# Three of the six gather loads of each half of an exchange are issued by ScalarE instead of SyncE

**Profile.** The page is one execution under the profiler, slowest core; times in us unless marked ns, Lnnn a source line. Parts: engine busy times, 40 slices in busy tenths (PEclk is TensorE's granted clock), DMA queues, the critical chain, the costliest instruction groups (busy, mean ns, idle before and its releaser), DMA issues. The chain is left out here.

```text
span 5869.2 us, 65117 instructions
## 1 busy us (share of the span) xinstructions
PE 4248.6 (72%) x18192; PEld 2047.7 (35%) x18192; DVE 3972.2 (68%) x6552; ACT 2260.2 (39%) x3269; POOL 1690.2 (29%) x1275
## 2 busy tenths in 40 slices
PE   2577777777777777777777777777777776777877
PEld 0233324333243433324333243332434333243332
DVE  5576676767767576775766767677675767757655
ACT  2234434243443434433344342434424344332423
POOL 5342331323323142330423313233231423303200
PEclk9888778797887988888787897878979888887988
DMA  2110111101111101111101111011111111111011
GB/s 66 36 31 21 44 39 44 38 12 44 44 40 39 33 28 37 44 38 39 44 12 44 41 42 38 12 44 44 42 37 31 29 38 44 38 39 44 8 44 44
DMA packets 117068, 216.77 MB, mean 37 GB/s; under 512 B 15600, under 2 KB 87216, under 8 KB 104128
## 3 DMA queue, kind: packets, MB, share of 16 engines
q1 hardware_dynamic: 116672, 212.02, 12.9%
HBM read 118.11 MB, written 58.72 MB: 30 GB/s over the span
## 5 line engine op out<-in xcount | busy, mean ns | idle before, releaser
L1114 DVE TENSOR_REDUCE mx<-ps_u 128x2 f32<-128x1024 f32 (+3 forms) x1024 | 1004.9, 1017 | 305.9 <-PE ps_u L578 150.9
L836 ACT ACTIVATE wide<-ps_u 128x1024 f32<-128x1024 f32 (+3 forms) x1024 | 851.0, 863 | 595.1 <-PE ps_u L597 322.9
L1394 POOL TENSOR_TENSOR cs<-state,c_row 128x512 f32<-128x512 f32 x480 | 755.9, 1575 | 985.0 <-ACT c_row L767 811.6
L575 PE MATMUL ps_u<-qkT 96*128 96x512 bf16 (+3 forms) x2048 | 720.7, 436 | 306.8 <-DMA qkT<-scratch 234.6
L1007 DVE TENSOR_TENSOR_SCAN state<-decay,drive 128x512 f32<-128x512 f32 x512 | 673.0, 1345 | 133.9 <-POOL cs L1394 110.5
L1398 POOL TENSOR_TENSOR acc<-acc,cs 128x512 f32<-128x512 f32 x480 | 700.8, 1460 | 70.2 <-POOL cs L1394 64.4
L597 PE MATMUL ps_u<-qkT 99*128 99x512 bf16 (+3 forms) x2048 | 642.5, 395 | 89.1 <-DMA qkT<-m_rows 72.8
L618 PE MATMUL ps_o<-wide,v_strip 128*32 128x512 f32 (+3 forms) x4096 | 506.6, 570 | 20.8 <-ACT wide L836 10.5
L1373 POOL TENSOR_SCALAR ve<-mv 128x4 f32<-128x4 f32 x80 | 18.8, 235 | 1648.3 <-DVE mv L1018 1648.3
L575 PEld LDWEIGHTS ps_u<-qkT 96*128 96x128 bf16 x2048 | 208.4, 114 | 707.0 <-issue 299.3
L546 PE MATMUL ps_b<-bc_parts,pick 96*128 96x512 bf16 x512 | 230.2, 450 | 253.7 <-DVE drive L995 194.9
(11 more groups left out here) (197 smaller groups left out, 6534.5 us busy)
## 6 DMA issues: line engine op xcount, KB each, us to landing
qkT<-scratch SPq DMA_DIRECT2D x384, 256.0 KB, 5.0
scratch<-wide SPq DMA_DIRECT2D x128, 384.0 KB, 4.6
fT<-pv SPq DMA_DIRECT2D x128, 128.0 KB, 2.8
zt<-pv SPq DMA_DIRECT2D x128, 128.0 KB, 2.8
x_tok<-in_x SPq DMA_DIRECT2D x16, 512.0 KB, 3.6
out<-base SPq DMA_DIRECT2D x16, 512.0 KB, 3.0
qkT<-m_rows SPq DMA_DIRECT2D x384, 4.0 KB
w_exp<-in_w_exp SPq DMA_DIRECT2D x1, 2048.0 KB
```

The lines of the kernel that those rows point to most:

```text
L575: mm = pe.matmul(bank[:, j, 0:n], qT[0:KQK, h, qt * P:(qt + 1) * P], kT[0:KQK, h, 0:n], start=True, stop=bool(l))
L836: act.activation(prob[i % 2][:, u, :, 0:n], bank[:, :, 0:n], ACT.Exp, scale=QK_SCALE).then_inc(g.evac["main", "act"], 1)
L1114: dve.tensor_reduce(mx[:, qt, h:h + 2], bank[:, :, 0:n], AX.X, ALU.max).then_inc(g.evac["main", "dve"], 1)
L1394: pool.tensor_tensor(dst, state[half][:], c_row[n % 2][:], ALU.mult).then_inc(state_used, 1)
```

**Old kernel.**

| | before |
|---|---|
| time, median of 3 runs (range) | 5866.02 us (5856.14 to 5866.74) |
| the profiled execution's own time | 5870.97 us |
| its span in the profile | 5869.2 us |
| TensorE (PE) busy | 4248.6 us, 72% |
| VectorE (DVE) busy | 3972.2 us, 68% |
| ScalarE (ACT) busy | 2260.2 us, 39% |
| GpSimd (POOL) busy | 1690.2 us, 29% |
| DMA queue q1, share of 16 engines | 12.9%, 212.02 MB |
| loads `qkT<-scratch` | 384 of 256.0 KB, median 5.0 us from issue to landing |
| stores `scratch<-wide` | 128 of 384.0 KB, median 4.6 us |

**Reference program.**

```python
# first attention (_L0_ffn_ref); the second has biases and LoRA terms and no mask
q = (h @ wq.T).reshape(B, S, H, hd).transpose(0, 2, 1, 3)
k = (h @ wk.T).reshape(B, S, H, hd).transpose(0, 2, 1, 3)
v = (h @ wv.T).reshape(B, S, H, hd).transpose(0, 2, 1, 3)
scores = jnp.einsum('bhqd,bhkd->bhqk', q, k) / jnp.sqrt(jnp.float32(hd))
...
probs = jax.nn.softmax(scores, axis=-1)
attn = jnp.einsum('bhqk,bhkd->bhqd', probs, v)
```

**Modification.** A function `load_products` issues the loads of a list of products from a given engine. SyncE calls it for products 0, 2 and 4 of each half, at the place where it issued all six. ScalarE calls it for products 1, 3 and 5. It does so for half 0 and then for half 1, each behind a wait for the stores of that half, at a point of its program after the evictions of Q, K and (in the first attention) V and before the first eviction of maxima. The semaphores that TensorE waits on and their counts are the same.

```diff
+        def load_products(eng, half, products):
+
+            for j in products:
+                qp, kp = QPARTS[j], KPARTS[j]
+                eng.dma_start(qkT[j:KQK:NPROD, :, half * H // 2:(half + 1) * H // 2, :].rearrange("d n h t -> d n (h t)"),
+                              a["scratch"][half, qp:4 + kp:3 + kp - qp].rearrange("n (d h) t -> d n (h t)", d=HD)
+                              ).then_inc(qk_loaded[half], 16)
+
...
                     sp.wait_ge(qk_stored, at["stored"][half])
-                    for j, (qp, kp) in enumerate(zip(QPARTS, KPARTS)):
-                        sp.dma_start(qkT[j:KQK:NPROD, :, half * H // 2:(half + 1) * H // 2, :].rearrange("d n h t -> d n (h t)"),
-                                     a["scratch"][half, qp:4 + kp:3 + kp - qp].rearrange("n (d h) t -> d n (h t)", d=HD)
-                                     ).then_inc(qk_loaded[half], 16)
+                    load_products(sp, half, range(0, NPROD, 2))
...
                         act.activation(v_heads(t), bank[:, 0:D].rearrange("p (h d) -> p h d", d=HD),
                                        ACT.Copy).then_inc(g.evac["main", "act"], 1)
 
+                for half in range(KD):
+                    act.wait_ge(qk_stored, (seq * 8 + 4 * l + 2 * half + 2) * 16)
+                    load_products(act, half, range(1, NPROD, 2))
+
                 def maxima_out(gr):
```

**Effect.** About level: a run takes 0.38% more time than it did.

The changed kernel takes 5890.38 us, the median of 13 runs (5883.64 to 5900.99), beside 5867.99 us of 13 runs of the kernel before (5855.78 to 5890.77). The ratio is 1.0038, with a 95% interval of 1.0026 to 1.0051: slower by 22 us. The profiled execution took 5900.99 us, span 5899.2 us; it is the slowest of the 13, so the two traces stand 30 us apart where the medians stand 22 us apart.

A forecast was written before the change was run, and what follows sets the result against it. The prediction took the DMA engines to set the landing of half 0, for which TensorE waits. Filling their unfilled slices was to save 0.5 us in each of 32 exchanges, 16 us in all, giving 5851 us, range 5822 to 5878.

The forecast's parts named there:

- TensorE stands still until half 0 has landed: At each of 32 exchanges, TensorE and VectorE wait for half 0's six loads; TensorE 7.3 us each, 234.6 us over the kernel.
- issuing doesn't set the landing: Half 0's loads: DMA engines set the landing, 7.5 us for six loads at about 210 GB/s, against 3.87 us of issuing.
- slices of time in which the DMA engines weren't full would be filled by the second queue: During half 0's loads: earlier issuing fills 0.9 us of slices; half counted, 0.5 us for each exchange, 16 us in all.
- The rival: Half 1's stores, issued earlier by SyncE, take turns with ScalarE's loads: 0.9 us lost per exchange, 5895 us; slower's chance 0.19.
- almost in full: At TensorE's wait for half 0, 7.3 us in each of 32 exchanges: landing gains or losses reach the end almost in full.
- ScalarE has nothing to do meanwhile: Before the maxima, ScalarE is idle, so its own issuing and its wait for half 1 cost nothing.

**Why the prediction was wrong.**

The forecast was 5851 us, 15 us faster; the kernel became 22 us slower, 5890.38 against 5867.99 us. The main cause is split in two. The six loads of half 0 land 0.24 us later in each of 32 exchanges, 7.6 us in sum. The rest, 14 to 15 us, is TensorE's granted clock, which lies low for more of the two MLPs behind the second attention. The first part is read from the traces, and its origin is shown by a run. For the second there are three pieces of evidence:

- In the traces the clock falls behind one gap of 2.8 us in the sine MLP in 7 of 14 turns before and in 14 of 14 with the change, 30.7 and 75.1 us at the low level.
- With this gap filled by idle matmuls in both kernels, those falls are gone from both, and the difference between the kernels drops from 22 to 8.0 us (5867.67 against 5859.72 us).
- It isn't a matter of one trace. The mean clock of a run falls in one of two groups, which in the traces go with whether the stretch ahead of the first exchange is recorded at 0.69 or at 0.955. In the lower and the higher group the changed kernel has 0.821 and 0.834 (13 runs), the kernel before 0.826 and 0.839 (55 runs). With the gap filled they are 0.824 and 0.836 against 0.826 and 0.838.

The steps of the prediction, one by one:

- That TensorE stands still until half 0 has landed, 7.3 us for each exchange, was right: the wait is 242.2 us with the change, 234.6 before. VectorE stood still for a shorter part of it, 5.8 us ahead of the first maximum in the exchange read.
- That issuing doesn't set the landing was right. SyncE was done with its loads in 2 us instead of 3.9, and a single load took 5.6 to 6.5 us to land instead of 5.0. The Trainium skill says the same (DMA: Bandwidth & Descriptors, "Issuing engines are not separate DMA queues"): engines that issue at the same time share the 16 DMA engines and save only the time of issuing. The traces agree: the share of the engines' time is 12.9% on one queue and 9.2 + 3.7% on two.
- The step that failed first is a term of the sum: that slices of time in which the DMA engines weren't full would be filled by the second queue, worth 0.5 us for each exchange, 16 us in all. They were worth nothing. With the stores of half 1 held back until half 0 had landed, first load to first matmul was 9.38 us with two queues, and 9.37 us with one before the change. So those slices held no time that earlier issuing could gain.
- The rival, that the stores of half 1 come early on SyncE's queue and take turns with ScalarE's loads, was the true mechanism of the later landing, and was mis-sized. It costs 9.60 less 9.38, 0.22 us for each exchange, 7 us; the text gave it 1.1 us, half of what the stores need at 350 GB/s. Its total of 5895 us came near the measured 5890 by luck, as two thirds of the loss have another cause. The Trainium skill (DMA: Bandwidth & Descriptors, "Queues, rings and completion order") says that each DMA engine goes round between the queues packet by packet. The traces agree in so far as the stores share the engines' time with the loads: one takes 5.5 us to land with the change, 4.6 before, and 3.0 when held back. Why this costs the loads only 0.22 us isn't shown.
- The step that failed second: that what the landing gains or loses goes to the end "almost in full". By it 7.6 us later would have been 5876 us. The kernel lost three times that, because the loops of TensorE met the clock otherwise: of 14 stretches behind the second attention 7 ran at a granted clock of 0.96 in 94.6 or 94.7 us before, and none with the change, at the same count of instructions. The Trainium skill (TensorE: Matmul & The Clock Gate, "What's actually happening") says of the slow matmuls at a kernel's start that their number varies from run to run, because the chip's observation of activity runs free of the program. Here the turns of one loop differ in this way: the same gap of 2.8 us was followed by a fall of the clock in one stretch and not in another, as the clock had last risen some half a microsecond earlier or later (8.1 to 8.6 against 9.0 to 9.3 us into the stretch).
- That ScalarE has nothing to do meanwhile was right in so far as its part alone costs nothing: with only half 1 split the ratio is 0.999 (0.998 to 0.9999), with only half 0 split 0.9999 (0.9986 to 1.0012).

Open remains why the clock comes out lower only when both halves are split. Half 0 alone is nearly as late (305.0 us in sum, 307.3 with both), and a matmul of 0.2 us in the kernel before delays nearly as much; both left the clock about as it was (0.827 and 0.837 in the two groups), at 1.000 and 1.001 of the time. By one trace of each kernel, the stretches at 0.96 are 7 of 14 before, 6 each with the delay alone, half 0 alone and half 1 alone, and 0, 2 and 3 in the kernels with both halves split and the gap open: as changed, with the stores held back, and with the delay added. The sum of these stretches follows the count only in part: 1441.0 us before, 1463.3 as changed, 1449.5 and 1442.9 in the other two. The 8.0 us between the filled kernels rest on two ratios that are each good to about 0.12%, 7 us, so the split of the 22 us is no finer than that. And delaying the changed kernel by 0.2 us for each exchange made it 13 us slower, with the low clock now in the second attention, so the loss isn't tied to one gap.

**What to carry to other kernels.**

Before splitting an exchange over two queues, look at the DMA engines in fine slices. Here they were at nine tenths in most slices from first to last load, earlier issuing brought nothing (9.38 against 9.37 us), and it let the stores behind come forward and share with the loads that were waited for (9.60 us). Where TensorE has gaps of some microseconds in every turn of a loop, a change of a few tenths of a microsecond elsewhere may go with another clock, and cost or give more than the change itself; compare the length and the granted clock of untouched stretches before explaining the whole difference by the changed one. A gap filled with idle matmuls is a test of this; here it was no loss in the kernel before (0.9988, 0.9976 to 1.0) and gave 23 us in the changed one.

**What the runs showed of the hardware that was not expected.**

- The two queues of SyncE and ScalarE gave the six loads no more rate than one: 9.38 against 9.37 us with the stores held back.
- The same 2.8 us without a matmul, in the same place of the loop, left the granted clock at the high level in some turns, and in others it fell to the low level for 3.4 or 6.8 us of dense work. A fall of 6.8 us makes a stretch of 94.6 us one of 97.6 us.
- Effects didn't add: 0.9999 and 0.999 with one half split, 1.0038 with both.
